# Who builds the one-hot matrices of a graph sum: VectorE all four of a quad, or VectorE two and ScalarE two

## The chip, the cores and the metric

One core of a Trainium2 chip runs the whole program in one launch. The metric is the device time of that core in microseconds (us), from which the kernels before and after the change are compared. The core's engines are TensorE (PE in the profile, its weight loads PEld), VectorE (DVE), ScalarE (ACT), GpSimd (POOL) and SyncE (SP), which here only issues DMAs. They run side by side and wait for each other through semaphores.

## What is computed

A small graph network on 3125 nodes of 256 features and 50000 edges sorted by destination: two graph-attention convolutions, a mixture of four experts, a relation attention over the same edges, and a mixture of eight experts, each added to x. The change lies in the relation attention alone. Cut to what matters:

```python
scores = einsum('ehd,ehd->eh', Q[dst], K[src] + 0.2 * rel[:, None, :]) / D ** 0.5
ex     = exp(scores - segment_max(scores, dst)[dst])
denom  = segment_sum(ex, dst)
agg    = segment_sum((ex / denom[dst])[:, :, None] * V[src], dst)   # the sums of this stage
```

The kernel sums `ex * V[src]` and `ex` together by destination, and divides afterwards.

## The kernel before

The sums are made by `aggregate`, called by `relation_attention` with the name `r_c`. Edges lie in chunks of 128, one edge in each partition, all edges of a chunk belonging to one tile of 128 nodes. Four chunks make a quad (`K` = 4), and there are 104 quads. For each chunk TensorE multiplies a one-hot matrix (128 edges by 128 nodes: a one where the edge's lane is the node's number) with the chunk's 261 columns (256 weighted values, 4 weights and a flag): that adds each edge's row to its node's row (line 1480). VectorE then adds the PSUM result to the running sum of the tile, `r_agg` (line 1504).

Everything works over a ring of four buffers (`RING` = 4), one quad in each. For a quad q:

- SyncE waits until TensorE has finished quad q - 4 (`summed`), and issues one DMA of 512 KB that brings the values back from DRAM (line 1404, `r_c_rows<-spill`).
- ScalarE waits for the same, copies the weights into the last columns of the rows (line 1424), waits for the landing, and multiplies the rows of the fourth chunk by their weights, one instruction for each of four heads (line 1429). The last of these signals `extended`.
- GpSimd waits for the landing and multiplies the rows of the first three chunks by their weights, one instruction a chunk (line 1414). The last signals `weighed`.
- VectorE builds the four one-hots in one instruction of 128x512, a comparison of the constant `iota` with the edges' lanes (line 1491, in `prepare`). It does this three quads ahead, after the adds of the quad before (for quad q + 3 after the adds of quad q), and signals `ready`.
- TensorE waits for `weighed`, `extended` and `ready` of the quad, then for each chunk until the PSUM bank it writes was added eight chunks ago (`added`), and multiplies. Each fp32 multiplication shows as two MATMUL records, so a quad has eight.

Ahead of the loop VectorE clears two copies of `r_agg` and prepares three quads. Each engine runs its own hardware loop over the quads with four quads in its body (`ring_loop`); there is no planner. Another stage, `c_a` of the convolutions, which has code of its own, builds all its one-hots on ScalarE (lines 2537 and 2540): the absolute difference of `iota` and lane for each chunk, and then one Relu of 1 - x over the quad.

Of the kernel before, what the change touches and what calls it, by code (L numbers as in the profile page):

```python
# [10 lines left out]
ACT = mybir.ActivationFunctionType  # L11
AX = mybir.AxisListType

P = 128
# [54 lines left out]
def wait_after(eng, sem, value):  # L69

    if not (isinstance(value, int) and value <= 0):
        eng.wait_ge(sem, value)


def round_of(q, b):

    return 16 // RING * (q - b)
# [772 lines left out]
def ring_loop(eng, count, body, peel_last=False):  # L850


    rounds = count // RING
    for b in range(RING):
        body(b, b)
    with eng.Fori(1, rounds - 1 if peel_last else rounds, 1) as j:
        for b in range(RING):
            body(RING * j + b, b)
    if peel_last:
        for b in range(RING):  # L860
            body(RING * (rounds - 1) + b, b)
# [504 lines left out]
def aggregate(nc, c, g, name, heads, width, spill, store, agg, kept=None, loads=()):  # L1366
# [6 lines left out]
    K = QUAD  # L1373
# [7 lines left out]
    with ExitStack() as s:  # L1381
        def sb(n, shape, dt=F32):
            return s.enter_context(nc.sbuf_tensor(f"{name}_{n}", shape, dt))

        def sem(n):
            return s.enter_context(nc.semaphore(f"{name}_{n}"))

        rows = sb("rows", [P, RING, K, AW]) if kept is None else None
        onehot = sb("onehot", [P, RING, K, P])
        ps = s.enter_context(nc.psum_tensor(f"{name}_psA", [P, BANKS, 512], F32))  # L1390
        loaded = [sem(f"loaded{b}") for b in range(RING)]
        weighed = sem("weighed")
        extended = sem("extended")

        ready = sem("ready")
        summed = sem("summed")
# [3 lines left out]
        with nc.Block() as block:  # L1400
            def reload_rows(sp):
                def body(q, b):
                    wait_after(sp, summed, K * (q + 1 - RING))
                    sp.dma_start(rows[:, b, :, 0:width],
                                 spill[bass.ds(q, 1), :, :].rearrange("a p (k n) -> (a p) k n", k=K)
                                 ).then_inc(loaded[b], 16)
                ring_loop(sp, quads, body)

            def weigh_rows(pool):
                def body(q, b):  # L1410
                    pool.wait_ge(loaded[b], round_of(q, b) + 16)
                    for k in range(K - 1):
                        per_head = rows[:, b, k, 0:width].rearrange("p (h n) -> p h n", h=heads)
                        last = nc.gpsimd.tensor_tensor(  # L1414
                            per_head, per_head,
                            store_flat[:, bass.ds((q * K + k) * W, heads)].unsqueeze(2)
                            .broadcast_to([P, heads, width // heads]), ALU.mult)
                    last.then_inc(weighed, 1)
                ring_loop(pool, quads, body)

            def extend_rows(act):
                def body(q, b):
                    wait_after(act, summed, K * (q + 1 - RING))
                    nc.scalar.activation(rows[:, b, :, width:AW], store[:, bass.ds(q * K, K), :], ACT.Copy)

                    act.wait_ge(loaded[b], round_of(q, b) + 16)
                    for h in range(heads):
                        part = rows[:, b, K - 1, h * width // heads:(h + 1) * width // heads]
                        last = nc.scalar.activation(part, part, ACT.Copy,
                                                    scale=store_flat[:, bass.ds((q * K + K - 1) * W + h, 1)])  # L1430
                    last.then_inc(extended, 1)
                ring_loop(act, quads, body)

            if kept is None:
                block.sync(reload_rows)
                block.gpsimd(weigh_rows)
                block.scalar(extend_rows)
            else:
                @block.sync
                def _(sp):  # L1440
                    for dst, source in loads:
                        sp.dma_start(dst, source).then_inc(fetched, 16)
                    if loads:
                        sp.wait_ge(fetched, 16 * len(loads))

                @block.scalar
                def _(act):

                    def body(q, b):
                        wait_after(act, summed, K * (q + 1 - RING))  # L1450
                        for k in range(K):
                            nc.scalar.activation(onehot[:, b, k, :], c.iota[:, :], ACT.Abs,
                                                 bias=g.lane[:, bass.ds(q * K + k, 1)], scale=-1.0).then_inc(extended, 1)
                        act.wait_ge(extended, K * (q + 1))
                        nc.scalar.activation(onehot[:, b, :, :], onehot[:, b, :, :], ACT.Relu, bias=1.0,
                                             scale=-1.0).then_inc(ready, 1)
                    ring_loop(act, quads, body)

                @block.gpsimd
                def _(pool):  # L1460
                    per_head = kept[:, :, 0:width].rearrange("p c (h n) -> p c h n", h=heads)
                    nc.gpsimd.tensor_tensor(per_head, per_head, store[:, :, 0:heads].unsqueeze(3)
                                            .broadcast_to([P, g.chunks, heads, width // heads]),
                                            ALU.mult).then_inc(weighed, 1)

            @block.tensor
            def _(pe):
                if kept is not None:
                    pe.wait_ge(weighed, 1)
                    kept_flat = kept[:, :, :].rearrange("p c w -> p (c w)")  # L1470

                def body(q, b):
                    if kept is None:
                        pe.wait_ge(weighed, q + 1)
                        pe.wait_ge(extended, q + 1)
                    pe.wait_ge(ready, q + 1)
                    for k in range(K):
                        wait_after(pe, added, K * q + k + 1 - BANKS)
                        weighted = rows[:, b, k, :] if kept is None else kept_flat[:, bass.ds((q * K + k) * AW, AW)]
                        nc.tensor.matmul(ps[:, (K * b + k) % BANKS, 0:AW], onehot[:, b, k, :], weighted,  # L1480
                                         start=True, stop=True).then_inc(summed, 1)
                ring_loop(pe, quads, body)

            @block.vector
            def _(v):
                for n in range(SUMS):
                    nc.vector.memset(agg[:, n, :, :], 0.0).then_inc(zeroed, 1)

                def prepare(q, b):

                    nc.vector.tensor_tensor(  # L1491
                        onehot[:, b, :, :], c.iota[:, :].unsqueeze(1).broadcast_to([P, K, P]),
                        g.lane[:, bass.ds(q * K, K)].unsqueeze(2).broadcast_to([P, K, P]),
                        ALU.is_equal).then_inc(ready, 1)

                registers = TileRegisters(nc, mybir.EngineType.DVE, g)

                def body(q, b):
                    tiles = registers.of(q, b)
                    for k in range(K):  # L1500
                        v.wait_ge(summed, q * K + k + 1)
                        wait_after(v, added, q * K + k + 1 - SUMS)
                        place = agg_flat[:, bass.ds(tiles[k] * AW + k % SUMS * (NT * AW), AW)]
                        nc.vector.tensor_tensor(place, place, ps[:, (K * b + k) % BANKS, 0:AW], ALU.add).then_inc(added, 1)  # L1504
                    if kept is None and not (isinstance(q, int) and q + RING - 1 >= quads):
                        prepare(q + RING - 1, (b + RING - 1) % RING)

                for b in range(RING - 1 if kept is None else 0):
                    prepare(b, b)
                v.wait_ge(zeroed, SUMS)  # L1510
                ring_loop(v, quads, body, peel_last=True)
                for n in range(1, SUMS):
                    v.wait_ge(added, quads * K + n - 1)
                    nc.vector.tensor_tensor(agg[:, 0, :, :], agg[:, 0, :, :], agg[:, n, :, :], ALU.add).then_inc(added, 1)
# [1848 lines left out]
```

## Time and profile before

| | |
|---|---|
| median of 3 runs | 3796.68 us (3790.2 to 3797.73) |
| the profiled execution's own time | 3803.26 us |
| its span, first to last instruction | 3801.1 us |
| first matmul of the stage `r_c` | 2849.0 us from the span's start |
| last matmul of the stage | 3097.4 us |
| busy in the whole span | PE 66%, DVE 63%, ACT 29%, POOL 48% |

The stages of the program follow one another, each behind a barrier of all engines, and the sums of the relation attention fill some 264 us of the 3801, from 2834 to 3098. The shares of the whole span say nothing of this stage, so all rows below are of it, or of an instruction elsewhere of a form that the change adds. In the rows, times are microseconds from the span's start unless they are called ns; "x104" is a count of instructions; what stands behind "<-" at the end of a row is what ended the engine's idle time just before.

### The profile page before, as it was taken

How to read it: one execution, taken by the hardware profiler on the slowest of the kernel's cores; microseconds unless marked ns; L12 is line 12 of the kernel's file. 1: busy time of each engine (PE TensorE's matmuls, PEld its weight loads, DVE VectorE, ACT ScalarE, POOL GpSimd, SP SyncE). 2: the span in 40 equal slices, each digit the busy share in tenths (PEclk: the TensorE clock that was granted, in tenths of full speed). 3: DMA queues.
4: the chain of work that ended last, by engine and by line, in shares of the span. 5: the costliest groups of instructions: out<-in, count | busy, mean ns of one | idle time of the engine just before them, and what ended most of it. 6: DMA issues, size and time to landing. Idle time of an engine off the chain costs nothing. (4 is left out here: it accounts for less than half of the span.)

```text
span 3801.1 us, 48491 instructions
## 1 busy us (share of the span) xinstructions
PE 2515.3 (66%) x11025; PEld 1601.4 (42%) x11026; DVE 2379.4 (63%) x6409; ACT 1117.8 (29%) x2852; POOL 1827.5 (48%) x1895
## 2 busy tenths in 40 slices
PE   0456655434656651799867748887818853999998
PEld 0333433223434431466645423333316642656556
DVE  5467877757767657244436588887869988233333
ACT  0233443223544541355532100000014430332333
POOL 1277777347777743677700047777718952000000
PEclk9777887766877885899968855555559986799999
DMA  2555455225445533222501269999927741200000
GB/s 81 118 128 133 128 132 132 35 67 133 131 121 126 135 70 97 34 35 31 59 23 46 85 205 347 347 349 329 328 90 214 217 128 47 32 1 0 0 0 34
DMA packets 360103, 451.31 MB, mean 119 GB/s; under 512 B 97168, under 2 KB 299942, under 8 KB 359806
## 3 DMA queue, kind: packets, MB, share of 16 engines
q0 software_dynamic: 82944, 223.79, 22.4%
q1 hardware_dynamic: 250552, 201.93, 18.1%
q10 hardware_dynamic: 26438, 23.66, 2.0%
q8 instruction: 66, 1.08, 0.1%
q14 instruction: 103, 0.84, 0.1%
HBM read 370.35 MB, written 78.88 MB: 118 GB/s over the span
## 5 line engine op out<-in xcount | busy, mean ns | idle before, releaser
L2505 POOL DMA_INDIRECT c_a_rows<-table,g_src_col x832 | 809.9, 973 | 353.2 <-issue 238.5
L1102 POOL DMA_INDIRECT r_a_rows<-table,r_a_slot x416 | 395.7, 951 | 463.9 <-DVE r_a_slot L1023 327.9
L2612 PE MATMUL c_a_psA<-c_a_rows,c_a_onehot 128*128 128x273 f32 (+1 forms) x1664 | 525.2, 454 | 86.1 <-ACT c_a_rows L2547 59.3
L1131 PE MATMUL r_a_psE<-r_query_parts,r_a_onehotT 128*128 x1248 | 342.0, 413 | 149.5 <-DVE r_store L1067 103.0
L2394 DVE TENSOR_TENSOR c_agg<-c_agg,c_a_psA 128x273 f32 (+1 forms) x832 | 356.0, 428 | 104.4 <-PE c_a_psA L2612 69.7
L2612 PEld LDWEIGHTS c_a_psA<-c_a_rows,c_a_onehot 128*128 128x128 f32 x1664 | 326.3, 216 | 207.3 <-ACT c_a_rows L2547 108.5
L2537 ACT ACTIVATE c_a_onehot<-iota,g_lane_col 128x128 f32<-128x128 f32 x832 | 265.7, 390 | 307.9 <-PE c_a_psA L2612 283.0
L2505 POOL DMA_INDIRECT t_a_rows<-table,g_src_col x288 | 272.5, 946 | 143.9 <-issue 83.9
L3183 DVE SCALAR_TENSOR_TENSOR xs<-l_e_psY,l_gate,xs 128x256 f32 (+1 forms) x200 | 83.5, 478 | 345.7 <-PE l_e_psY L3123 345.4
L1414 POOL TENSOR_TENSOR r_c_rows<-r_c_rows,r_store 128x256 f32<-128x256 f32 x312 | 233.5, 778 | 106.2 <-DMA r_c_rows<-spill 104.5
L3144 ACT ACTIVATE l_e_hidden<-l_e_psH,l_bias,l_scale 128x512 f32<-128x512 f32 (+1 forms) x224 | 162.7, 731 | 359.4 <-PE l_e_psH L3111 359.0
L1480 PE MATMUL r_c_psA<-r_c_rows,r_c_onehot 128*128 128x261 f32 x832 | 212.1, 398 | 64.7 <-DVE r_c_onehot L1491 28.0
L1131 PEld LDWEIGHTS r_a_psE<-r_query_parts,r_a_onehotT 128*128 128x128 bf16 x1248 | 121.5, 120 | 218.5 <-issue 165.7
L1480 PEld LDWEIGHTS r_c_psA<-r_c_rows,r_c_onehot 128*128 128x128 f32 x832 | 151.2, 191 | 125.5 <-DVE r_agg L1504 76.7
L3111 PE MATMUL l_e_psH<-l_xT,l_w 128*128 (+2 forms) x448 | 182.6, 553 | 7.6 <-PEq L3257 7.4
L3111 PE MATMUL l_e_psH<-l_e_hidden,l_w 128*128 128x512 f32 (+1 forms) x448 | 181.1, 547 | 0.0
L1356 ACT ACTIVATE r_b_val<-r_b_ps 104x512 f32<-104x512 f32 x4 | 2.4, 597 | 607.2 <-PE r_b_ps L1316 607.2
L3123 PE MATMUL l_e_psY<-l_wo,l_e_hidden 128*128 128x256 f32 x800 | 180.7, 380 | 0.0
L2594 PE MATMUL c_a_psE<-c_node_parts,c_a_onehotT 128*128 x832 | 96.0, 187 | 120.8 <-DVE c_a_onehotT L2372 118.9
L2384 DVE TENSOR_TENSOR c_a_rows<-c_a_rows 128x256 f32<-128x256 f32 x416 | 170.5, 420 | 3.4 <-ACT c_a_rows L2570 3.4
L1504 DVE TENSOR_TENSOR r_agg<-r_agg,r_c_psA 128x261 f32 x416 | 158.7, 421 | 14.7 <-PE r_c_psA L1480 11.8
L3123 PEld LDWEIGHTS l_e_psY<-l_wo,l_e_hidden 128*128 128x128 f32 x800 | 151.8, 190 | 37.9 <-issue 10.3
(608 smaller groups left out, 4492.6 us busy)
## 6 DMA issues: line engine op xcount, KB each, us to landing
spill<-r_a_rows SPq DMA_DIRECT2D x104, 512.0 KB
r_c_rows<-spill SPq DMA_DIRECT2D x104, 512.0 KB, 4.9
c_a_lanes<-g_lane_rows SPq DMA_DIRECT2D x208, 128.0 KB, 3.3
c_a_rows<-table,g_src_col POOLq DMA_INDIRECT x832
r_a_lanes<-g_lane_rows ACTq DMA_DIRECT2D x104, 128.0 KB
t_a_lanes<-g_lane_rows SPq DMA_DIRECT2D x72, 128.0 KB
r_a_kinds<-g_type_rows ACTq DMA_DIRECT2D x104, 64.0 KB
r_a_rows<-table,r_a_slot POOLq DMA_INDIRECT x416
```

Source lines behind the costliest of these rows:

```text
L1102: nc.gpsimd.indirect_dma_start(out=rows[:, b, k, :], out_offset=None, in_=table[:, :], in_offset=bass.IndirectOffsetOnAxis(ap=slot[:, b, k ...
L1131: last = nc.tensor.matmul(psE[:, h, n, i * NV:(i + 1) * NV], onehotT[:, h, k, :], nodes_flat[:, bass.ds(tiles[k] * (PARTS * NV) + part * N ...
L1414: last = nc.gpsimd.tensor_tensor(per_head, per_head, store_flat[:, bass.ds((q * K + k) * W, heads)].unsqueeze(2) .broadcast_to([P, heads, ...
L1480: nc.tensor.matmul(ps[:, (K * b + k) % BANKS, 0:AW], onehot[:, b, k, :], weighted, start=True, stop=True).then_inc(summed, 1)
L2384: nc.vector.tensor_tensor(per_head, per_head, mine[:, width:width + H].unsqueeze(2) .broadcast_to([P, H, width // H]), ALU.mult).then_inc( ...
L2394: nc.vector.tensor_tensor(place, place, psA[:, n % BANKS, 0:RW], ALU.add).then_inc(added, 1)
L2505: nc.gpsimd.indirect_dma_start(out=rows[:, q % RQ, k, 0:width + H], out_offset=None, in_=table[:, :], in_offset=bass.IndirectOffsetOnAxis( ...
L2537: nc.scalar.activation(onehot[:, q % RING, k, :], c.iota[:, :], ACT.Abs, bias=g.lane[:, chunk:chunk + 1], scale=-1.0).then_inc(measured, 1)
L2612: nc.tensor.matmul(psA[:, n % BANKS, 0:RW], onehot[:, q % RING, k, :], rows[:, q % RQ, k, :], start=True, stop=True).then_inc(summed, 1)
L3111: last = nc.tensor.matmul(psA[:, banks[layer] + m, 0:tiles * P], weights[:, e, k, m * P:(m + 1) * P], src, start=(k == 0), stop=(k == inpu ...
L3123: last = nc.tensor.matmul(psB[:, e % 2, t // 2, (t % 2) * D:(t % 2 + 1) * D], bufs[-1][:, e % 2, k, t * P:(t + 1) * P], last_w[:, e, k, :] ...
L3144: nc.scalar.activation(bufs[layer][:, e % 2, m, 0:tiles * P], psA[:, banks[layer] + m, 0:tiles * P], func, bias=bias[:, e, m:m + 1], scale ...
```

## The change

Of the four one-hots of a quad VectorE builds the first two in one instruction of half the size. ScalarE builds the other two: two instructions that take the absolute difference of `iota` and lane for a chunk, a wait until these are written (a new semaphore, `measured`), and one Relu of 1 - x over both. These three stand in ScalarE's order of work between the copy of the weights and the wait for the landing. TensorE needs no new wait, since `extended` comes from a later instruction of ScalarE.

```diff
         weighed = sem("weighed")
-        extended = sem("extended")
+        extended, measured = sem("extended"), sem("measured")
+        BY_VECTOR = 2
...
                     wait_after(act, summed, K * (q + 1 - RING))
                     nc.scalar.activation(rows[:, b, :, width:AW], store[:, bass.ds(q * K, K), :], ACT.Copy)
-
+                    for k in range(BY_VECTOR, K):
+                        nc.scalar.activation(onehot[:, b, k, :], c.iota[:, :], ACT.Abs,
+                                             bias=g.lane[:, bass.ds(q * K + k, 1)], scale=-1.0).then_inc(measured, 1)
+                    act.wait_ge(measured, (K - BY_VECTOR) * (q + 1))
+                    nc.scalar.activation(onehot[:, b, BY_VECTOR:K, :], onehot[:, b, BY_VECTOR:K, :], ACT.Relu, bias=1.0,
+                                         scale=-1.0)
                     act.wait_ge(loaded[b], round_of(q, b) + 16)
...
                     nc.vector.tensor_tensor(
-                        onehot[:, b, :, :], c.iota[:, :].unsqueeze(1).broadcast_to([P, K, P]),
-                        g.lane[:, bass.ds(q * K, K)].unsqueeze(2).broadcast_to([P, K, P]),
+                        onehot[:, b, 0:BY_VECTOR, :], c.iota[:, :].unsqueeze(1).broadcast_to([P, BY_VECTOR, P]),
+                        g.lane[:, bass.ds(q * K, BY_VECTOR)].unsqueeze(2).broadcast_to([P, BY_VECTOR, P]),
                         ALU.is_equal).then_inc(ready, 1)
```

## Rows read from the trace of the kernel before

**Rows 1.** Busy time of each engine in a stretch of the stage (windows)
```profile
core 0: us, PE busy (x) PEld busy (x) DVE busy (x) ACT busy (x) POOL busy (x), PEclk, DMA share, GB/s
2965.00:2980.00 15.00, 13.18 (x54) 9.48 (x54) 14.10 (x31) 7.78 (x34) 14.22 (x21) 1.00 0.73 221
```

**Rows 2.** All TensorE multiplications of the stage (the tile `r_c_psA`)
```profile
L1480 PE MATMUL r_c_psA<-r_c_rows,r_c_onehot x832: 380/384/775, 2849.0 to 3097.4; 128*128 128x261 f32 x167
```

**Rows 3.** Timeline of four quads: start, us, instruction, [idle before <- what ended it]
```profile
2962.11 2.03 PE L1480 MATMUL r_c_psA<-r_c_rows,r_c_onehot 128*128 128x261 f32 x8 [0.32 <-POOL r_c_rows L1414]
...
2962.30 1.07 ACT L1429 ACTIVATE r_c_rows<-r_c_rows,r_store 128x64 f32<-128x64 f32 x4 [1.41 <-DMA r_c_rows<-spill]
2962.34 4.46 POOL L1414 TENSOR_TENSOR r_c_rows<-r_c_rows,r_store 128x256 f32<-128x256 f32 x6 [0.36 <-DMA r_c_rows<-spill]
...
2963.27 0.21 ACT L1424 ACTIVATE r_c_rows<-r_store 128x20 f32 x1
...
2966.93 2.03 PE L1480 MATMUL r_c_psA<-r_c_rows,r_c_onehot 128*128 128x261 f32 x8 [0.18 <-POOL r_c_rows L1414]
...
2967.10 2.20 POOL L1414 TENSOR_TENSOR r_c_rows<-r_c_rows,r_store 128x256 f32<-128x256 f32 x3 [0.30 <-DMA r_c_rows<-spill]
...
2969.43 2.03 PE L1480 MATMUL r_c_psA<-r_c_rows,r_c_onehot 128*128 128x261 f32 x8 [0.47 <-POOL r_c_rows L1414]
...
2969.52 2.31 POOL L1414 TENSOR_TENSOR r_c_rows<-r_c_rows,r_store 128x256 f32<-128x256 f32 x3 [0.21 <-DMA r_c_rows<-spill]
2969.53 0.68 DVE L1491 TENSOR_TENSOR r_c_onehot<-iota,g_lane_col 128x512 f32<-128x512 f32 x1
...
2971.95 1.37 PE L1480 MATMUL r_c_psA<-r_c_rows,r_c_onehot 128*128 128x261 f32 x5 [0.49 <-POOL r_c_rows L1414]
```

**Rows 4.** SyncE's queue in 2964.2 to 2964.5 (timeline)
```profile
2964.32 0.54 SPq L1404 DMA_DIRECT2D r_c_rows<-spill  x1
```

**Rows 5.** Groups of instructions, 2834 to 3100: busy us, mean ns | idle before
```profile
L1429 ACT ACTIVATE r_c_rows<-r_c_rows,r_store 128x64 f32<-128x64 f32 x416 | 110.8, 337 | 130.3 <-DMA r_c_rows<-spill 130.3
L1491 DVE TENSOR_TENSOR r_c_onehot<-iota,g_lane_col 128x512 f32<-128x512 f32 x104 | 89.1, 859 | 0.0
L1424 ACT ACTIVATE r_c_rows<-r_store 128x20 f32 x100 | 20.5, 205 | 7.3 <-PE r_c_psA L1480 7.3
```

**Rows 6.** The same view for GpSimd, 2850 to 3090, without the start
```profile
L1414 POOL TENSOR_TENSOR r_c_rows<-r_c_rows,r_store 128x256 f32<-128x256 f32 x299 | 218.5, 760 | 22.8 <-DMA r_c_rows<-spill 21.1
```

**Rows 7.** Timeline of the last quad, beside which VectorE builds no one-hot
```profile
3093.84 1.75 POOL L1414 TENSOR_TENSOR r_c_rows<-r_c_rows,r_store 128x256 f32<-128x256 f32 x3 [0.31 <-DMA r_c_rows<-spill]
```

**Rows 8.** VectorE's 128x256 with both inputs in SBUF, in another stage (page, groups)
```profile
L2384 DVE TENSOR_TENSOR c_a_rows<-c_a_rows 128x256 f32<-128x256 f32 x416 | 170.5, 420 | 3.4 <-ACT c_a_rows L2570 3.4
```

**Rows 9.** Landing of the stage's DMAs, 2850 to 3090: count, KB each, median us
```profile
r_c_rows<-spill SPq DMA_DIRECT2D x100, 512.0 KB, 4.9
```

**Rows 10.** The same for 2873 to 2881.5, and these DMAs in the timeline
```profile
r_c_rows<-spill SPq DMA_DIRECT2D x4, 512.0 KB, 4.1
...
2873.12 8.11 SPq L1404 DMA_DIRECT2D r_c_rows<-spill  x4
```

**Rows 11.** The same for 2885 to 2891, and these DMAs in the timeline
```profile
r_c_rows<-spill SPq DMA_DIRECT2D x3, 512.0 KB, 5.1
...
2885.03 4.98 SPq L1404 DMA_DIRECT2D r_c_rows<-spill  x3
```

**Rows 12.** Timeline of a quad's one-hots where ScalarE builds all four
```profile
641.35 1.28 ACT L2537 ACTIVATE c_a_onehot<-iota,g_lane_col 128x128 f32<-128x128 f32 x4 [1.22 <-PE c_a_psA L2612]
642.65 0.63 ACT L2540 ACTIVATE c_a_onehot<-c_a_onehot 128x512 f32<-128x512 f32 x1
```

**Rows 13.** ScalarE's groups elsewhere: one chunk's difference, and a 128x256
```profile
L2537 ACT ACTIVATE c_a_onehot<-iota,g_lane_col 128x128 f32<-128x128 f32 x832 | 265.7, 390 | 307.9 <-PE c_a_psA L2612 283.0 <-PEq L2714 24.3
...
L2567 ACT ACTIVATE c_a_weight<-c_a_weight 128x256 f32<-128x256 f32 x13 | 5.4, 416 | 79.0 <-DVEq L2445 79.0
```

**Rows 14.** TensorE's first multiplications of the stage (timeline)
```profile
2849.01 1.21 PE L1480 MATMUL r_c_psA<-r_c_rows,r_c_onehot 128*128 128x261 f32 x2 [28.02 <-DVE r_c_onehot L1491]
```

## The prediction

> **What bounds the kernel now.** The stages follow one another behind barriers, so a microsecond won in this one is a microsecond of the whole, and only this stage is to be read. I read first how busy its engines are, then who starts when in a timeline of four quads, then the durations.
>
> The busy times invite a wrong reading. In 15 us VectorE is busy for 14.10, GpSimd for 14.22, TensorE for 13.18 and ScalarE for 7.78, with the clock fully granted [rows 1]: VectorE looks full and ScalarE half empty, as if the moved work had to pay. The pace is 103.9 quads (831 multiplications after the first, eight a quad) in 3097.4 - 2849.0 = 248.4 us, or 2.39 us a quad [rows 2].
>
> The timeline shows what sets that pace [rows 3]. GpSimd's three multiplications end at 2962.34 + 4.46 = 2966.80 (two quads in one row), 2967.10 + 2.20 = 2969.30 and 2969.52 + 2.31 = 2971.83; TensorE starts at 2966.93, 2969.43 and 2971.95. Each time it is 0.12 or 0.13 later, and the eight records then take 2.03 us without a hole, so within a quad TensorE waits for no add of VectorE. VectorE keeps up; it does not lead.
>
> What GpSimd waits for is its DMA, and that closes a ring. TensorE works from 2962.11 to 2964.14 [rows 3]; SyncE issues the next DMA into that buffer at 2964.32 [rows 4]; GpSimd starts on it at 2969.52, 5.20 later; it takes 2.31; TensorE starts at 2971.95 [rows 3]. The sum is 2.03 + 0.18 + 5.20 + 2.31 + 0.12 = 9.84 us for four quads, 2.46 a quad on this turn. On average a turn is 4 x 2.39 = 9.56. The stage is bound by the **latency of the ring of four**: landing, GpSimd, TensorE. Work that isn't in that ring is worth nothing, however busy its engine.
>
> **VectorE's smaller instruction.** It is not in the ring, but it meets GpSimd. Without a one-hot beside it GpSimd's three instructions take 1.75 us [rows 7]; on average they take 3 x 218.5 / 299 = 2.19 [rows 6]. So a one-hot costs GpSimd 0.44 a quad. At 2969.52 and 2969.53 the two start together, and GpSimd takes 2.31 instead of 1.75 while the one-hot runs its 0.68 [rows 3]; the one-hot's own mean is 0.859 [rows 5], as it waits too. No row shows this form with half the columns. VectorE's 128x256 with both inputs in SBUF takes 0.42 in another stage [rows 8], so the half saves 0.68 - 0.42 = 0.26. I take the whole 0.26 off GpSimd's stall, which leaves 0.18 a quad, because the stall follows the length of the instruction in the only pair of rows that has it. The bounds are 0 (the short one-hot fits into GpSimd's idle time, 22.8 us in 100 quads [rows 6]) and the full 0.44 (only that they meet matters).
>
> A turn of the ring gets 0.26 shorter, a quad 0.26 / 4 = 0.065, the stage 104 x 0.065 = 6.8 us, if landing stays. **Landing does not stay.** Its median is 4.9 us [rows 9]. Four DMAs that were issued (8.11 - 0.54) / 3 = 2.52 us apart landed in 4.1 [rows 10], three that were (4.98 - 0.54) / 2 = 2.22 apart in 5.1 [rows 11]. From 2.39 to 2.22 landing grows by 0.2, or 1.2 us for each microsecond of pace. With x won a quad: 4x = 0.26 - 1.2x, so x = 0.05, and 104 quads give **5.2 us**. The new pace is 2.34.
>
> **At the start** TensorE waits for the first one-hot of VectorE, behind the clearing of the sums [rows 14]: 0.26 shorter once, **0.3 us**. ScalarE's first halves are built there under the landing and the clearing.
>
> **ScalarE's three instructions.** Today its five take from 2962.30 to 2963.27 + 0.21 = 2963.48, 1.18 us a quad, though their rows add up to 1.28: neighbours overlap by 0.1 [rows 3]. Four differences of a chunk take 1.28 and one takes 0.39 [rows 12, 13], so a further one adds (1.28 - 0.39) / 3 = 0.30, and two take 0.69. The wait before Relu shows as 642.65 - 642.63 = 0.02 [rows 12]; I take it so in the loop too. Relu over 128x256 has no row; 128x512 takes 0.63 [rows 12], another function over 128x256 takes 0.42 [rows 13], which I take. Sum: 1.18 + 0.69 + 0.02 + 0.42 = 2.31, and 2.11 if two more seams overlap by 0.1. Both are under 2.34, so I cost it at **nothing**: the new work lies ahead of the wait for the landing, where ScalarE idles now (1.41 us before one quad [rows 3]). Its buffers are free by then, as the copy ahead of it has the same wait. If it slips, the multiplications of the fourth chunk queue behind it and TensorE behind those; these take 1.07 after the landing where GpSimd needs 1.75 or more [rows 3, 7], so 0.7 is in hand. That cover is thin as a pace: every 0.1 us by which ScalarE's quad is over 2.34 costs 10.4 us. The functions need no table load where they stand between others now [rows 12].
>
> **The sum.** 5.2 + 0.3 = 5.5 us less. The profiled span of 3801.1 becomes 3795.6 and that execution's 3803.26 becomes 3797.8; but it lay above all three timed runs, so the forecast starts from their median, 3796.68, and is **3791.2 us**.
>
> **The rivals.**
>
> VectorE was the bound after all. Then the pace falls to TensorE's 2.03 and the 0.13 behind GpSimd, 2.16 a quad: 104 x 0.23 = 24 us less, 3773. For it speaks VectorE's 94% [rows 1]; against it that each start of TensorE follows GpSimd's end by the same 0.12 or 0.13 [rows 3]. The Trainium skill, Perfetto Trace Analysis, section Identifying the Most-Contended Engine, says to take the engine with the highest occupancy and to work on that first; by that rule this rival would be the forecast, and the trace of this stage speaks against it. Chance 0.08.
>
> The stall vanishes. A turn loses 0.44, the stage 104 x 0.44 / 4 = 11.4, or 104 x 0.44 / 5.2 = 8.8 with the slower landing: 3785 to 3788. GpSimd idles more when it is faster, which makes room; but VectorE builds when TensorE's quad has been added, about when the next landing frees GpSimd, as in the rows where they start together. Chance 0.12.
>
> Nothing comes of it: the stall is one of meeting, not of length, or landing takes all that is won. A landing of 5.1 already takes 0.2 of the 0.26. The time is then 3795 to 3797. Chance 0.16.
>
> ScalarE becomes the bound, and the kernel is slower. If its instructions did not overlap in this loop, a quad would take 4 x 0.337 + 0.205 + 2 x 0.390 + 0.416 = 2.75 [rows 5, 13], 0.36 over today's pace: 37 us more, 3834. It decides from 2.39 us a quad; at 2.5 it would cost 11 us. Against it speaks that the loop's four multiplications take 1.07 and not 4 x 0.337 = 1.35 [rows 3, 5]. The Trainium skill, ScalarE: Activation LUTs, section Rules for kernel authors, tells one to budget some 0.3 us for each activation and 0.83 ns an element; by that, as an estimate, eight instructions and 788 columns make 3.05 us, and the kernel would be 69 us slower. The trace disagrees where it can be seen, with 1.07 us for four of 64 columns instead of 1.41. Chance 0.09.
>
> **How the numbers follow.** The forecast (2 to 9 us less) gets the remaining 0.55. The range leaves out the first and the last rival, 0.17 together, and reaches from the stall's vanishing to no gain, with some 2 us at each end for the scatter of the runs (3790 to 3798): 3783 to 3799. A measurement of this kernel tells some 0.2%, or 7.6 us, from no change. Beyond that lie the first two rivals (0.20) and the better end of the forecast (0.13): faster 0.33. Slower are the last rival and 0.02 of scatter: 0.11. The rest, 0.56, is within.
>
> **What the profile after would show.** GpSimd's mean of three near 1.93 instead of 2.19; the one-hot near 0.42 alone; TensorE still 0.13 behind GpSimd; landing at 5.0; multiplications from first to last in some 243 us; ScalarE busy for 2.1 to 2.3 of 2.34. VectorE's share should fall with hardly any gain. I am wrong if TensorE starts behind ScalarE, if GpSimd's instructions stay at 2.19, or if the landing goes beyond 5.1.

## The result, and the profile after

The changed kernel takes 3790.62 us (median of 22 runs) against 3797.09 of the kernel before, run beside it: 6.5 us less, a ratio of 0.9981 with a 95% interval of 0.9972 to 0.9990. The forecast was 3791.2, 5.5 us less. Single runs of either kernel scatter by 10 us and more, most of it ahead of this stage: in the thirteen profiles of this study the first matmul of `r_c` comes between 2834.1 and 2857.9 us, and from the last one to the end it is 695.6 to 703.7 us, though the program is the same there. So beside each timed ratio I read the stage inside the profile, from the first to the last multiplication.

After the change, all multiplications of the stage (as [rows 2]), the busy times of 15 us (as [rows 1]), GpSimd's group without the start (as [rows 6]), and the DMAs' landing (as [rows 9]):

```profile
L1486 PE MATMUL r_c_psA<-r_c_rows,r_c_onehot x832: 381/383/772, 2853.3 to 3096.3; 128*128 128x261 f32 x167
...
2965.00:2980.00 15.00, 13.44 (x55) 9.52 (x54) 13.20 (x34) 14.17 (x55) 12.98 (x21) 1.00 0.76 221
...
L1415 POOL TENSOR_TENSOR r_c_rows<-r_c_rows,r_store 128x256 f32<-128x256 f32 x295 | 186.2, 660 | 46.5 <-DMA r_c_rows<-spill 45.7
...
r_c_rows<-spill SPq DMA_DIRECT2D x100, 512.0 KB, 4.9
```

The stage takes 3096.3 - 2853.3 = 243.0 us instead of 248.4, or 2.34 us a quad instead of 2.39. GpSimd's three instructions take 3 x 186.2 / 295 = 1.89 us instead of 2.19, and it idles 46.5 us behind its DMAs instead of 22.8. VectorE is busy for 13.2 of 15 us and not 14.1, ScalarE for 14.2 and not 7.8: the engine that looked half empty is now the fullest, and the stage is faster.

The same stretch of the timeline as [rows 3]:

```profile
2961.96 2.03 PE L1486 MATMUL r_c_psA<-r_c_rows,r_c_onehot 128*128 128x261 f32 x8 [0.42 <-POOL r_c_rows L1415]
2962.05 0.41 DVE L1497 TENSOR_TENSOR r_c_onehot<-iota,g_lane_col 128x256 f32<-128x256 f32 x1
2962.18 1.07 ACT L1435 ACTIVATE r_c_rows<-r_c_rows,r_store 128x64 f32<-128x64 f32 x4
2962.24 1.84 POOL L1415 TENSOR_TENSOR r_c_rows<-r_c_rows,r_store 128x256 f32<-128x256 f32 x3 [0.41 <-DMA r_c_rows<-spill]
...
2963.15 0.20 ACT L1425 ACTIVATE r_c_rows<-r_store 128x20 f32 x1
2963.26 0.68 ACT L1427 ACTIVATE r_c_onehot<-iota,g_lane_col 128x128 f32<-128x128 f32 x2
2963.97 0.42 ACT L1430 ACTIVATE r_c_onehot<-r_c_onehot 128x256 f32<-128x256 f32 x1
2964.21 1.62 PEld L1486 LDWEIGHTS r_c_psA<-r_c_rows,r_c_onehot 128*128 128x128 f32 x8 [0.63 <-DVE r_agg L1510]
2964.21 2.03 PE L1486 MATMUL r_c_psA<-r_c_rows,r_c_onehot 128*128 128x261 f32 x8 [0.22 <-DVE r_agg L1510]
```

GpSimd ends at 2962.24 + 1.84 = 2964.08 and TensorE starts at 2964.21, the same 0.13 later as before, whatever the bracket behind the row names: a wait for several semaphores is put down to one of them, and here the arithmetic of starts and ends decides. It holds for the whole stage: from the 7th to the 100th quad, TensorE starts 0.13 us behind GpSimd's last multiplication in all 94 quads of the kernel before and in 91 of the changed one. ScalarE's quad is a chain without holes in this stretch; its four multiplications end at 2963.25, 0.83 ahead of GpSimd's last, so it is full but not waited for.

### The profile page after: what moved, and what is told of

Its sections match the earlier page's. It is cut to its first block and busy times, and to the rows that moved or that the text cites. A ratio compares the mean times of both kernels' runs of the same rounds, so it can differ in the third digit from the quotient of the medians.

```text
span 3797.8 us, 49103 instructions
## 1 busy us (share of the span) xinstructions
PE 2523.6 (66%) x11025; PEld 1611.4 (42%) x11026; DVE 2352.7 (62%) x6409; ACT 1218.1 (32%) x3164; POOL 1798.7 (47%) x1895
## 5 line engine op out<-in xcount | busy, mean ns | idle before, releaser
L1415 POOL TENSOR_TENSOR r_c_rows<-r_c_rows,r_store 128x256 f32<-128x256 f32 x312 | 203.4, 682 | 130.5 <-DMA r_c_rows<-spill 129.6
L1486 PE MATMUL r_c_psA<-r_c_rows,r_c_onehot 128*128 128x261 f32 x832 | 210.6, 399 | 60.6 <-DVE r_c_onehot L1497 27.8
```

The lines of the kernel that those rows point to most:

```text
L1415: last = nc.gpsimd.tensor_tensor(per_head, per_head, store_flat[:, bass.ds((q * K + k) * W, heads)].unsqueeze(2) .broadcast_to([P, heads, ...
```

## The experiments

Two theories beside the ring: VectorE's load was the bound (then what counts is how much is taken off VectorE), or ScalarE's new load already holds the kernel up. Two more have to be answered: GpSimd's own load is the bound, as it is the busiest engine (14.22 of 15 us [rows 1]), or the DMA engines can move no more. The first of these doesn't fit the result: 0.30 us off every quad of GpSimd would then have won 104 x 0.30 = 31 us, and the stage won 5.4. The other is answered by the signal by chunk, below. All times are against the kernel before, run on the same chip.

**VectorE's half alone.** ScalarE's three instructions are taken out of the changed kernel.

```diff
-                    for k in range(BY_VECTOR, K):
-                        nc.scalar.activation(onehot[:, b, k, :], ... ACT.Abs ...)
-                    act.wait_ge(measured, (K - BY_VECTOR) * (q + 1))
-                    nc.scalar.activation(onehot[:, b, BY_VECTOR:K, :], ... ACT.Relu ...)
...
-                        nc.tensor.matmul(..., onehot[:, b, k, :], weighted,
+                        nc.tensor.matmul(..., onehot[:, b, k % BY_VECTOR if kept is None else k, :], weighted,
```

> VectorE builds two one-hots of a quad as in the change, ScalarE none; the third and fourth chunk are multiplied with the one-hots of the first and second, so the sums are other sums. Ring theory: GpSimd's three as after the change, 1.90 us, and ScalarE is not in the ring, so the stage takes the same 243 us from first to last multiplication and the kernel stays within 2 us of the changed one, some 6 us under the kernel before. Rival, ScalarE's new work already holds the ring up: 3 us or more faster than the changed kernel, pace under 2.30 us a quad.

Ratio 0.9983 (0.9973 to 0.9993). Its multiplications run from 2848.5 to 3090.0, 241.5 us, and GpSimd's three take 3 x 183.7 / 292 = 1.89. Two profiles of the changed kernel itself gave 243.0 and, below, 240.4, so there is no difference to see: the gain is on VectorE's side, and ScalarE's work costs nothing that these runs can tell.

**ScalarE's half beside.** The kernel before, with ScalarE's three instructions added into a buffer of their own.

```diff
+        twin = sb("twin", [P, RING, K - BY_VECTOR, P])
...
+                    for k in range(BY_VECTOR, K):
+                        nc.scalar.activation(twin[:, b, k - BY_VECTOR, :], c.iota[:, :], ACT.Abs, ...)
+                    act.wait_ge(measured, (K - BY_VECTOR) * (q + 1))
+                    nc.scalar.activation(twin[:, b, :, :], twin[:, b, :, :], ACT.Relu, ...)
```

> The kernel before, with VectorE's whole one-hot, and ScalarE's three instructions added, writing into a buffer that nobody reads. Ring theory: GpSimd's three stay at 2.20 us, ScalarE's quad of 2.1 us fits into 2.39, the stage takes 248 us and the kernel is the kernel before within 2 us. Rival, the three instructions cost time of their own: 4 us or more slower.

Ratio 0.9993 (0.9982 to 1.0004), 2839.5 to 3088.0 = 248.5 us, GpSimd's three 3 x 212.8 / 292 = 2.19. It is the kernel before, as far as the interval tells. The two halves of the change are thereby told apart: one gives the gain, the other shows no effect.

**Other shares.** `BY_VECTOR` = 1 and 3 in the changed kernel.

> VectorE builds one one-hot of a quad, ScalarE three. GpSimd's stall shrinks to less than 0.1 us (three in 1.80). ScalarE's quad grows from about 2.13 by one difference of a chunk (0.30) and 128 columns of Relu (0.10) to 2.53 us, over the 2.33 of the ring: ScalarE becomes the bound, the stage takes some 263 us and the kernel is 13 us slower than the kernel before. Rival, ScalarE's overlap is smaller than I took it (2.31 for the change): 2.7 us a quad, 33 us slower. If only GpSimd's stall mattered: 9 us faster.

> VectorE builds three one-hots of a quad, ScalarE one. If GpSimd's stall follows the length of VectorE's instruction, its three take some 2.05 us (between 2.20 and 1.90) and the stage 246 us, 2.5 to 3.5 us under the kernel before. If the stall is one of meeting and the half fell short of it by luck, 2.20 and the time of the kernel before. If VectorE's load were the bound, half of the changed kernel's gain as well, but with GpSimd at 2.20.

With three one-hots on VectorE: ratio 0.9982 (0.9971 to 0.9992), 2856.2 to 3100.0 = 243.8 us. The stage gained 4.6 us where I expected about 3; the timed interval, 3 to 11 us, doesn't tell it from the changed kernel. With one: ratio 1.0022 (1.0010 to 1.0033), 2834.1 to 3092.4 = 258.3 us, 2.49 a quad. GpSimd's groups, with three and then with one on VectorE, and two quads of the latter:

```profile
L1415 POOL TENSOR_TENSOR r_c_rows<-r_c_rows,r_store 128x256 f32<-128x256 f32 x291 | 197.9, 708 | 33.2 <-DMA r_c_rows<-spill 32.4
```

```profile
L1415 POOL TENSOR_TENSOR r_c_rows<-r_c_rows,r_store 128x256 f32<-128x256 f32 x294 | 177.3, 630 | 69.5 <-DMA r_c_rows<-spill 69.5
...
2960.51 1.80 POOL L1415 TENSOR_TENSOR r_c_rows<-r_c_rows,r_store 128x256 f32<-128x256 f32 x3 [0.59 <-DMA r_c_rows<-spill]
...
2962.19 1.05 ACT L1435 ACTIVATE r_c_rows<-r_c_rows,r_store 128x64 f32<-128x64 f32 x4
...
2963.15 0.20 ACT L1425 ACTIVATE r_c_rows<-r_store 128x20 f32 x1
2963.26 0.97 ACT L1427 ACTIVATE r_c_onehot<-iota,g_lane_col 128x128 f32<-128x128 f32 x3
2963.43 2.03 PE L1486 MATMUL r_c_psA<-r_c_rows,r_c_onehot 128*128 128x261 f32 x8 [0.47 <-DVE r_agg L1510]
...
2964.26 0.52 ACT L1430 ACTIVATE r_c_onehot<-r_c_onehot 128x384 f32<-128x384 f32 x1
2964.68 1.05 ACT L1435 ACTIVATE r_c_rows<-r_c_rows,r_store 128x64 f32<-128x64 f32 x4
```

GpSimd's three take 1.81, 1.89, 2.04 and 2.19 us on average with 128, 256, 384 and 512 columns on VectorE. These averages mix two kinds of quad. Where VectorE's one-hot lies inside GpSimd's three instructions (it starts behind the start of the first and ends ahead of the end of the third), the three take 1.80, 1.94, 2.07 and 2.20 us in the median. Where it is done before GpSimd starts they take the undisturbed 1.75, as in this quad of the changed kernel:

```profile
2927.32 0.42 DVE L1497 TENSOR_TENSOR r_c_onehot<-iota,g_lane_col 128x256 f32<-128x256 f32 x1
...
2927.93 1.76 POOL L1415 TENSOR_TENSOR r_c_rows<-r_c_rows,r_store 128x256 f32<-128x256 f32 x3 [0.96 <-DMA r_c_rows<-spill]
```

So the stall follows the length of VectorE's instruction: 0.05, 0.19, 0.32 and 0.45 us where the two meet, 0.13 for each 128 columns. And a shorter one-hot misses GpSimd more often: it lies inside in 81 of the last 100 quads of the kernel before, in 55 of the changed one.

With one one-hot on VectorE the bound has changed hands. GpSimd ends at 2962.31, but TensorE starts at 2963.43, 0.19 after ScalarE's 2962.19 + 1.05 = 2963.24 (the same 0.19 in 90 of the 94 quads from the 7th to the 100th); ScalarE's own quad is 2964.68 - 2962.19 = 2.49 us, the pace. The bracket names VectorE here too, wrongly. The rival "ScalarE becomes the bound" is real, one chunk further on; it cost 258.3 - 248.4 = 9.9 us in the stage where I expected some 15, as ScalarE's quad is 2.49 and not 2.53.

**The ring made shorter.** TensorE waits for GpSimd chunk by chunk, in the changed kernel and in the kernel before. Nothing is computed less or faster.

```diff
                     for k in range(K - 1):
                         ...
                         last = nc.gpsimd.tensor_tensor(..., ALU.mult)
-                    last.then_inc(weighed, 1)
+                        last.then_inc(weighed, 1)
...
-                    if kept is None:
-                        pe.wait_ge(weighed, q + 1)
-                        pe.wait_ge(extended, q + 1)
+                    if kept is None:
+                        pe.wait_ge(copied, q + 1)
                     pe.wait_ge(ready, q + 1)
                     for k in range(K):
+                        if kept is None and k < K - 1:
+                            pe.wait_ge(weighed, (K - 1) * q + k + 1)
+                        elif kept is None:
+                            pe.wait_ge(extended, q + 1)
```

`copied` is signalled by ScalarE's last instruction ahead of its wait for the landing.

> The changed kernel, but GpSimd signals each chunk that it has weighed, and TensorE waits chunk by chunk, not for the whole quad. Nothing is computed less or faster; the ring alone gets shorter, as TensorE ends some 1.0 us after GpSimd's last chunk and not 2.16. Ring theory: a turn of 9.3 us loses 1.0 and gets back up to 0.3 by slower landings, 2.1 to 2.2 us a quad, with TensorE (2.03), VectorE (2.1) and ScalarE (2.13) close behind: 13 to 22 us under the changed kernel, some 20 to 28 under the kernel before. Rival, VectorE's or ScalarE's load sets the pace of 2.33: no change.

> The same signal by chunk in the kernel before, where VectorE builds all four one-hots. Ring theory: the ring would allow 2.2 us, but VectorE's quad (four adds 1.52, a one-hot of 0.68 to 0.86) needs 2.2 to 2.38 and GpSimd's 2.16: a gain of 2 to 18 us over the kernel before, and 5 us or more slower than the same signal in the changed kernel, so the change would be worth more here than the 6.5 us alone. Rival: both gain the same.

In the changed kernel: ratio 0.9926 (0.9907 to 0.9945), 28 us less, the best kernel of this study. In the kernel before: 0.9975 (0.9963 to 0.9986), 9 us less. The stages and the busy times (columns as in [rows 1]), first of the changed kernel's, then of the other:

```profile
L1489 PE MATMUL r_c_psA<-r_c_rows,r_c_onehot x832: 381/383/774, 2845.8 to 3069.2; 128*128 128x261 f32 x167
...
2965.00:2980.00 15.00, 14.85 (x57) 9.08 (x56) 13.77 (x37) 14.78 (x59) 13.16 (x21) 1.00 0.82 247
```

```profile
L1484 PE MATMUL r_c_psA<-r_c_rows,r_c_onehot x832: 381/383/774, 2842.3 to 3079.8; 128*128 128x261 f32 x167
...
2850.30:3071.80 221.50, 199.23 (x780) 137.43 (x779) 214.28 (x482) 114.29 (x486) 210.32 (x292) 1.00 0.78 230
```

The stage falls to 223.4 us (2.15 a quad) in the one and to 237.5 (2.29) in the other. Only the wait moved, so the ring was the bound of both. GpSimd's three still take 1.90 us in the one, and the same data come at 247 GB/s instead of 221, so neither GpSimd's load nor what the DMA engines can move was the bound of the changed kernel. And what the change is worth depends on the signal: with the quad's 5.4 us in the stage (8.0 by a second profile of the changed kernel, below), with the chunk's 14.1 (some 19 in the timed runs), because VectorE with all four one-hots is busy for 214.28 of 221.5 us and comes next: in 74 of the 94 quads TensorE starts 0.05 us behind the add that frees its PSUM bank. With two, ScalarE (14.78 of 15) and TensorE (14.85) are near their ends instead.

**A lighter landing.** Half of each DMA, in the changed kernel.

```diff
-                    sp.dma_start(rows[:, b, :, 0:width], spill[...])
+                    ks = slice(0, K if isinstance(q, int) and q < RING else K // 2)
+                    sp.dma_start(rows[:, b, ks, 0:width], spill[...][:, ks, :])
```

> The changed kernel, but from the fifth quad on each DMA brings the first two chunks of a quad alone (256 KB); the other two keep what the ring's buffers hold, so the sums are other sums. Every engine has the same instructions. Ring theory: landing falls by 0.8 to 1.5 us, the pace to 2.05 to 2.15 us, where TensorE and ScalarE end it: 18 to 28 us under the changed kernel. If an engine's load were the bound of the changed kernel: no change.

```profile
L1487 PE MATMUL r_c_psA<-r_c_rows,r_c_onehot x832: 381/383/773, 2834.6 to 3052.4; 128*128 128x261 f32 x167
...
r_c_rows<-spill SPq DMA_DIRECT2D x97, 256.0 KB, 2.7
...
2965.00:2980.00 15.00, 14.55 (x59) 10.34 (x59) 14.51 (x37) 14.75 (x58) 12.58 (x22) 1.00 0.41 122
```

Ratio 0.9922 (0.9903 to 0.9941), 217.8 us, 2.10 a quad. Landing fell by 2.2 us, more than I allowed, and the pace to ScalarE's 2.10, with the same instructions on every engine. GpSimd's three fell too, to 1.79 us, as VectorE's one-hots now meet them less often, but that is 0.1 of the turn beside the landing's 2.2. So no engine's load was the bound of the changed kernel. ScalarE's is the bound of this one: in 90 of the 94 quads TensorE starts 0.19 us behind ScalarE's last multiplication, and ScalarE's five and three are 2.10 us, at the lower of my two sums (2.11).

**One input instead of two.** VectorE's two one-hots in two instructions that read one full tensor and one value per partition.

```diff
-                    nc.vector.tensor_tensor(onehot[:, b, 0:BY_VECTOR, :], ..., ALU.is_equal).then_inc(ready, 1)
+                    for k in range(BY_VECTOR):
+                        last = nc.vector.tensor_scalar(onehot[:, b, k, :], c.iota[:, :],
+                                                       g.lane[:, bass.ds(q * K + k, 1)], None, ALU.is_equal)
+                    last.then_inc(ready, 1)
```

> The changed kernel, but VectorE builds its two one-hots with two instructions of 128x128 that compare the constant with one lane value per partition, so that only one full tensor is read from SBUF. If GpSimd's stall comes from the second full input of VectorE's instruction, GpSimd's three take 1.75 us and the kernel is 2 to 4 us under the changed one. If any one-hot of VectorE stalls GpSimd, 1.90 or more, and no gain.

The ratio was 0.9994 (0.9980 to 1.0007): no gain over the changed kernel, where I expected 2 to 4 us. A second run stood beside the changed kernel and beside the form with the signal by chunk:

> The changed kernel once more, beside the next two on one chip. The stage from first to last multiplication in 243 us, the kernel 5 to 8 us under the kernel before. If its gain was of that one chip's runs: no difference.

> VectorE's one-hots with one full input each, once more: its profile had GpSimd's three at 1.76 us and a stage of 238.8 us, but its timed runs were only 2 us under the kernel before. If the stage's profile holds, 8 to 11 us under the kernel before and 3 to 5 under the changed kernel beside it. If something outside the stage gives it back, the stage stays at 239 us and the time at that of the changed kernel or above.

> Both at once: VectorE's one-hots with one full input, and GpSimd's signal by chunk. The ring would allow about 2.05 us, but ScalarE's quad takes 2.10 (the pace at which it held the kernel with half the load) and VectorE's about 2.0 to 2.4, as its one-hots took 0.89 a quad. Expected 2.10 to 2.15, a stage of 219 to 224 us, 26 to 31 us under the kernel before: no more than 4 us better than the signal by chunk in the changed kernel. If GpSimd's stall were still in the ring: 5 us or more better.

The changed kernel gave 0.9979 (0.9969 to 0.9990), as the first time, with a stage of 3084.7 - 2844.3 = 240.4 us. The one-input form gave 0.9992 (0.9978 to 1.0006), and with the signal by chunk 0.9986 (0.9976 to 0.9996), far from the 0.992 or so that I expected. GpSimd's group and VectorE's one-hots (shortest, median, longest ns) of the first one-input run:

```profile
L1415 POOL TENSOR_TENSOR r_c_rows<-r_c_rows,r_store 128x256 f32<-128x256 f32 x291 | 170.1, 615 | 56.9 <-DMA r_c_rows<-spill 56.3
...
L1498 DVE TENSOR_SCALAR r_c_onehot<-iota,g_lane_col x208: 164/422/735, 2839.8 to 3075.3; 128x128 f32<-128x128 f32 x104
```

GpSimd is free: 3 x 170.1 / 291 = 1.75 us, the undisturbed time of [rows 7]. But VectorE pays instead. Its instruction takes 0.16 us at the shortest and 0.42 in the median, so two of them take 0.84 where the one of two inputs takes 0.45 in the median (0.36 at the shortest). By chunk this decides:

```profile
2959.68 2.03 PE L1489 MATMUL r_c_psA<-r_c_rows,r_c_onehot 128*128 128x261 f32 x8 [0.34 <-DVE r_agg L1513]
...
2962.03 1.44 DVE L1513 TENSOR_TENSOR r_agg<-r_agg,r_c_psA 128x261 f32 x4 [0.58 <-PE r_c_psA L1489]
...
PE r_c_psA L1489 <- DVE r_agg L1513: 23.4, 47, 0.8
...
PE r_c_psA L1489 <- POOL r_c_rows L1415: 0.6, 2, 0.3
```

There the stage takes 3097.5 - 2857.9 = 239.6 us, TensorE waits for VectorE's adds 47 times, 23.4 us, and VectorE itself stands idle for 0.58 ahead of a quad's adds although TensorE's quad ran from 2959.68 to 2961.71. The trace shows part of what fills that hole: from 2960.99 to 2961.59 VectorE's queue loads the numbers of the tiles for two quads (line 964), as it does every second quad in each of these kernels. Whether that holds up the adds was not tried. Here the brackets fit the starts: in 77 of the 94 quads TensorE starts 0.06 us behind the add that frees its PSUM bank. My sum for this run left VectorE's new waits out. What stays open also: with the quad's signal both one-input profiles show a stage of 238.4 and 238.6 us, some 2 to 5 below the changed kernel, while their ratios are 0.0013 above its, some 5 us, with intervals that overlap; where the executions without that profile lose it isn't settled.

## Why the forecast held, and where two of its steps were off

The frame held: the stage is bound by the ring of landing, GpSimd and TensorE, and VectorE's load matters only through GpSimd's stall. The two halves, the signal by chunk and the lighter landing each show it. The forecast of 5.5 us stands against 6.5 timed (3.8 to 10.6 by the interval) and 5.4 in the profiled stage. That it came so near is partly luck, as two terms were off and cancelled.

By its steps. **VectorE's smaller instruction**: the half was priced at 0.42 from another stage and takes 0.42 alone. **GpSimd's stall**: it fell from 0.44 to 0.14 and not to 0.18; the term was sized at 0.26 and measured 0.30 a turn. Where the two meet, the stall fell from 0.45 to 0.19, just the 0.26; the rest comes from the quads in which the shorter one-hot is done before GpSimd starts. That the stall follows the length was a guess, since the rows had it for one length alone; the other shares show it. The Trainium skill, SBUF — State Buffer, section Who interferes with whom, says that a VectorE instruction with two inputs in SBUF contends with a GpSimd instruction that reads SBUF. The trace agrees on who meets, as the one-input form frees GpSimd, though it then waits itself. The same section of the Trainium skill calls the ports that the two share an exclusive lock. The traces nearly agree: where the two meet, GpSimd's three take longer by the shortest time of the one-hot (0.23, 0.36, 0.50 and 0.63 us for 128 to 512 columns) less 0.18 us.

**Landing**: I let it grow by 1.2 us for each microsecond of pace, 0.06 in all. The slope came from one pair of rows; the other pair, 4.1 at 2.52 and 4.9 at 2.39, would have given some 6. It did not grow: from a DMA's issue to GpSimd's first multiplication it takes 5.01 us on average before, and 5.04 and 5.01 in the two profiles of the changed kernel (quads 9 to 100). Even at 2.14 us a quad, with the signal by chunk, it is 5.19. So the term was close to nothing, and without it and with 0.30 a turn the sum is 104 x 0.30 / 4 = 7.8 us. The pace from the 7th to the 100th quad says the same: 2.392 us before and 2.314 in both profiles after, which makes 104 x 0.078 = 8.1. The second profile's stage gained 8.0. The first one's 5.4, so near the forecast, is luck of the ends: its first six quads took 16.6 us instead of 15.3, its last five 11.1 instead of 10.6.

**The start**: 27.8 us of wait for the first one-hot instead of 28.02 [rows 14], 0.2 and not 0.3. **ScalarE at nothing**: it held, with 2.10 us a quad under a pace of 2.34, and its cover, 0.83 us ahead of GpSimd in the timeline above, was not needed.

Of the rivals, VectorE as the bound is refuted for the quad's signal and comes true by chunk in the kernel before. The vanishing stall is what the one-input form showed, with another bill. ScalarE as the bound comes at three one-hots of four. That nothing comes of the change is ruled out by the interval, which ends at 0.9990. The first rival also took VectorE for the busiest engine, while [rows 1] has GpSimd ahead of it, 14.22 to 14.10; neither was the bound.

## What to carry to other kernels

Where four or so buffers go round between a DMA and three engines, add up one turn and divide by the buffers before reading any busy share: if that is the pace, only what lies in the turn is worth cutting, and a full engine beside it is not. Work moved between two engines can pay through a third that one of them was holding up. And a wait for a whole group, where the consumer works through it piece by piece, is worth a look in such a turn: here that wait and the change together took 28 us off, where the change alone took 6.5.

## What the runs showed of the hardware

VectorE's comparison of 128 columns with one value per partition took 164 ns at the shortest and 422 in the median beside GpSimd, against 228 and 352 for the form with two full inputs: it didn't slow GpSimd and waited itself. The form with two full inputs did slow GpSimd's three multiplications when it ran beside them, to 1.80, 1.94, 2.07 and 2.20 us with 128, 256, 384 and 512 columns, from 1.75. A DMA of 256 KB landed in 2.7 us where 512 KB took 4.9, each behind others of its kind, so here half of the data took 45% of the landing away. ScalarE's activations follow each other faster than they last: three of 128 columns, 386 ns each, stand in 0.97 us.
